# An AdaLN block with attention and experts: the experts' first layer as three float32r products

## The edit

The first layer's two operands are each split into a float32r half and a float32r rest, and FL becomes three products of float32r: high x high, low x high and high x low, twelve matmuls of 512 columns for a tile instead of four in f32. The halves of the weights are made for each tile in two buffers, two tiles ahead: ScalarE copies 128x1024 to `w1_high` twice (`round_w1`), VectorE subtracts into `w1_low` twice (`rest_w1`). The modulation moves from VectorE to ScalarE, which makes it twice, once rounded into `xT_high` and once in f32 into `xT` (four instructions of 128x128); VectorE subtracts into `xT_low` (`rest_x`). In ScalarE's order the modulation of tile t+1 and the copies for tile t+2 stand between the copy of `h` and the relus of tile t. FL waits for `xT_high_ready`, for `w1_rounded` and `w1_rest` once per k, and for `xT_ready` before the second product. The loops over tiles are written out on TensorE, ScalarE, VectorE and SP. To make room, `x_tile`, `h`, `hT`, `xT` and `y` become parts of `mixed`, which `experts` doesn't use otherwise. The last turning of rows, of a tile that doesn't exist, is no longer made, nor the load for it.

```diff
+        free = keep["mixed"][:].rearrange("p t d -> p (t d)")
+        h = free[:, 0:FF * P]
...
-        xT = sb("ex_xT", [P, KD, P], F32)
+        xT = free[:, 4 * FF * P:4 * FF * P + KD * P].rearrange("p (k q) -> p k q", k=KD)
+        xT_high = sb("ex_xT_high", [P, KD, P], F32R)
+        xT_low = sb("ex_xT_low", [P, KD, P], F32R)
+        w1_high = sb("ex_w1_high", [P, 2, KD, FF * P], F32R)
+        w1_low = sb("ex_w1_low", [P, 2, KD, FF * P], F32R)
...
-            def first_layer(tile):
-                e = pe.value_load(owner[0:1, bass.ds(tile, 1)], min_val=0, max_val=E - 1)
-                pe.wait_ge(xT_ready, tile + 2)
+            def first_layer(tile, u):
+                pe.wait_ge(xT_high_ready, tile + 1)
                 for i in range(HALVES):
 
                     pe.wait_ge(h_copied[i], tile + 1)
-                    for k in range(KD):
-                        ins = nc.tensor.matmul(ps_h[i][:], xT[:, k, :],
-                                               w1[:, bass.ds(e, 1), k, i * C:(i + 1) * C].rearrange(
-                                                   "p a f -> p (a f)"), start=k == 0, stop=k == KD - 1)
+                    cols = slice(i * C, (i + 1) * C)
+                    for n, (x_part, w) in enumerate(((xT_high, w1_high), (xT_low, w1_high), (xT_high, w1_low))):
+                        if i == 0 and n == 1:
+                            pe.wait_ge(xT_ready, tile + 2)
+                        for k in range(KD):
+                            if i == 0 and n == 0:
+                                pe.wait_ge(w1_rounded, tile * KD + k + 1)
+                            if i == 0 and n == 2:
+                                pe.wait_ge(w1_rest, tile * KD + k + 1)
+                            ins = nc.tensor.matmul(ps_h[i][:], x_part[:, k, :], w[:, u, k, cols],
+                                                   start=n == 0 and k == 0, stop=n == 2 and k == KD - 1)
                     ins.then_inc(hidden[i], 1)
...
-            over_queue(pe, tile_steps)
+            for tile in range(1, TILES):
+                tile_steps(tile, tile % 2)
...
+            def round_w1(tile):
+                u = tile % 2
+                if tile >= 2:
+                    act.wait_ge(hidden[HALVES - 1], tile - 1)
+                e = act.value_load(owner[0:1, bass.ds(tile, 1)], min_val=0, max_val=E - 1)
+                for k in range(KD):
+                    nc.scalar.copy(w1_high[:, u, k], w1[:, bass.ds(e, 1), k, :].rearrange("p a f -> p (a f)")
+                                   ).then_inc(w1_rounded, 1)
+
+            def modulate(tile):
+                act.wait_ge(x_turned, tile + 3)
+                if tile >= 1:
+                    act.wait_ge(hidden[HALVES - 1], tile)
+                    act.wait_ge(xT_ready, tile + 1)
+                for to, done in ((xT_high, xT_high_ready), (xT, xT_full)):
+                    for k in range(KD):
+                        ins = nc.scalar.activation(to[:, k, :], ps_x[:, k * P:(k + 1) * P], ACT.Identity,
+                                                   scale=mod_cols[:, 6 + k:7 + k], bias=mod_cols[:, 4 + k:5 + k])
+                    ins.then_inc(done, 1)
+
             def tile_steps(tile):
...
                 nc.scalar.copy(h[:, 0:C], ps_h[0][:]).then_inc(h_copied[0], 1)
+                if tile + 1 < TILES:
+                    modulate(tile + 1)
+                if tile + 2 < TILES:
+                    round_w1(tile + 2)
+                e = act.value_load(owner[0:1, bass.ds(tile, 1)], min_val=0, max_val=E - 1)
                 act.wait_ge(h_turned, tile + 1)
...
-            def modulate(tile):
-                dve.wait_ge(x_turned, tile + 3)
-                for k in range(KD):
-                    ins = nc.vector.tensor_scalar(xT[:, k, :], ps_x[:, k * P:(k + 1) * P], mod_cols[:, 6 + k:7 + k],
-                                                  mod_cols[:, 4 + k:5 + k], ALU.mult, ALU.add)
-                ins.then_inc(xT_ready, 1)
+            def rest_x(tile):
+                dve.wait_ge(xT_full, tile + 1)
+                nc.vector.tensor_tensor(xT_low[:], xT[:], xT_high[:], ALU.subtract).then_inc(xT_ready, 1)
+
+            def rest_w1(tile):
+                u = tile % 2
+                e = dve.value_load(owner[0:1, bass.ds(tile, 1)], min_val=0, max_val=E - 1)
+                for k in range(KD):
+                    dve.wait_ge(w1_rounded, tile * KD + k + 1)
+                    nc.vector.tensor_tensor(w1_low[:, u, k], w1[:, bass.ds(e, 1), k, :].rearrange("p a f -> p (a f)"),
+                                            w1_high[:, u, k], ALU.subtract).then_inc(w1_rest, 1)
...
+            def tile_steps(tile, u):
                 copy_hidden(tile)
-                modulate(tile + 1)
-                if not isinstance(tile, int) or tile + 1 < TILES:
+                if tile + 1 < TILES:
                     read_meta(tile + 1, 1 - u)
+                    rest_x(tile + 1)
+                if tile + 2 < TILES:
+                    rest_w1(tile + 2)
                 answer(tile - 1, 1 - u)
```

More of the change, by code:

```diff
@@ L1668, in experts @@
         gates, owner_of, spill = keep["gates"], keep["owner_of"], keep["spill"]
-        x_tile = sb("ex_x_tile", [P, 2, WIDTH], F32)
+        free = keep["mixed"][:].rearrange("p t d -> p (t d)")
+        h = free[:, 0:FF * P]
+        hT = free[:, FF * P:2 * FF * P].rearrange("p (f q) -> p f q", f=FF)
+        y = free[:, 2 * FF * P:2 * FF * P + 2 * D].rearrange("p (u d) -> p u d", u=2)
+        x_tile = free[:, 3 * FF * P:3 * FF * P + 2 * WIDTH].rearrange("p (u d) -> p u d", u=2)
         sign = sb("ex_sign", [P, 1], F32)
@@ L1676, in experts @@
         answer_to = sb("ex_answer_to", [P, TILES], U32)
-        xT = sb("ex_xT", [P, KD, P], F32)
-        h = sb("ex_h", [P, FF * P], F32)
-        hT = sb("ex_hT", [P, FF, P], F32)
-        y = sb("ex_y", [P, 2, D], F32)
+        xT = free[:, 4 * FF * P:4 * FF * P + KD * P].rearrange("p (k q) -> p k q", k=KD)
[3 more added lines that the diff above has]
+        w1_low = sb("ex_w1_low", [P, 2, KD, FF * P], F32R)
         ps_x = psum("ex_ps_x", [P, C], F32)
@@ L1688, in experts @@
         w2_in = sem("ex_w2_in")
+        w1_rounded = sem("ex_w1_rounded")
+        w1_rest = sem("ex_w1_rest")
+        xT_high_ready = sem("ex_xT_high_ready")
+        xT_full = sem("ex_xT_full")
         x_turned = sem("ex_x_turned")
@@ L1703, in experts @@
         block = ctx.enter_context(nc.Block())
[L1705 to L1709, removed]
         @block.sync
@@ L1717, in load @@
                 sp.wait_ge(x_turned, tile + 1)
-                if not isinstance(tile, int) or tile >= 2:
+                if tile >= 2:
                     sp.wait_ge(meta_read, tile - 1)
@@ L1726, in _ @@
                 sp.dma_start(w2[:, e], dram["W2"][e].rearrange("(f p) d -> p f d", p=P)).then_inc(w2_in, 16)
[L1727 to L1730, removed]
+            for tile in range(2, TILES):
+                load(tile, tile % 2)
             sp.wait_ge(y_added, 16 * TILES)
@@ L1790, in _ @@
             turn_rows(0, 0, 1)
-            first_layer(0)
+            first_layer(0, 0)
             pe.wait_ge(w2_in, 16 * 3)
@@ L1794, in _ @@
             turn_hidden(0)
-            def tile_steps(tile, u, it):
-                first_layer(tile)
-                turn_rows(tile + 1, 1 - u, it + 2)
+            def tile_steps(tile, u):
+                first_layer(tile, u)
+                if tile + 1 < TILES:
+                    turn_rows(tile + 1, 1 - u, (tile + 1) // 2 + 1)
                 second_layer(tile - 1, 1 - u)
                 turn_hidden(tile)
-            over_queue(pe, tile_steps)
+            for tile in range(1, TILES):
+                tile_steps(tile, tile % 2)
             second_layer(TILES - 1, (TILES - 1) % 2)
@@ L1808, in _ @@
             act.sem_inc(rectified, FF)
+            def round_w1(tile):
+                u = tile % 2
+                if tile >= 2:
+                    act.wait_ge(hidden[HALVES - 1], tile - 1)
[13 more added lines that the diff above has]
+                    ins.then_inc(done, 1)
             def tile_steps(tile):
-                e = act.value_load(owner[0:1, bass.ds(tile, 1)], min_val=0, max_val=E - 1)
                 act.wait_ge(meta_read, tile + 1)
@@ L1820, in tile_steps @@
                                          bias=b1[:, bass.ds(e * FF + f, 1)]).then_inc(rectified, 1)
-            tile_steps(0)
-            over_queue(act, lambda tile, u, it: tile_steps(tile))
+            act.wait_ge(keep["weights_in"], 16 * (1 + NC + E - 3))
+            round_w1(0)
+            modulate(0)
+            round_w1(1)
+            for tile in range(TILES):
+                tile_steps(tile)
         @block.vector
@@ L1829, in _ @@
             dve.sem_inc(y_ready, 2)
-            def modulate(tile):
-                dve.wait_ge(x_turned, tile + 3)
+            def rest_x(tile):
[4 more added lines that the diff above has]
```

(25 more changed lines are left out.)

1 line of the change is left out of this document (removed).

## What the kernel has to compute

```python
scores = x_flat @ gate_w + gate_b
topk_vals, topk_idx = jax.lax.top_k(scores, TOP_K)          # TOP_K = 2 of 8 experts
topk_probs = jax.nn.softmax(topk_vals, axis=-1)
combine = jnp.einsum('tk,tke->te', topk_probs, one_hot)
h = jax.nn.relu(jnp.einsum('td,edf->etf', x_flat, W1) + b1[:, None, :])   # 256 -> 1024
y = jnp.einsum('etf,efd->etd', h, W2) + b2[:, None, :]                     # 1024 -> 256
out = jnp.einsum('te,etd->td', combine, y)
```

## The kernel as it stood

| | |
|---|---|
| median of 3 runs | 2058.83 us (2058.4 to 2059.37) |
| profiled execution | 2059.94 us, span 2058.1 us from first to last instruction |
| TensorE busy, share of the span | 1825.8 us, 89% |
| ScalarE | 1336.0 us, 65% |
| VectorE | 465.4 us, 23% |
| GpSimd | 290.5 us, 14% |
| `experts` | from about 1453 us to the end |

### One profiled run, no edit

One profiled execution on the slowest core, in us unless ns is written; L12 is line 12 of the kernel. 1 busy time (PEld: TensorE's weight loads), 2 busy tenths in 40 slices (PEclk: granted clock), 3 DMA queues, 4 the chain that ended last, 5 costly groups with the idle time before them and its releaser, 6 DMA issues. The chain is left out here.

```text
span 2058.1 us, 47091 instructions
## 1 busy us (share of the span) xinstructions
PE 1825.8 (89%) x18425; PEld 948.7 (46%) x18426; DVE 465.4 (23%) x1368; ACT 1336.0 (65%) x1649; POOL 290.5 (14%) x333
## 2 busy tenths in 40 slices
PE   4944999999999989999999997674699999999995
PEld 3832333333333333333333332563376767676663
DVE  4954000000000000000000000545233333333331
ACT  3723899998999989999999997221233333333331
POOL 1000100001100011000111000456112121212111
PEclk8975999999999999999999999766799999999998
DMA  4464400004000040000000000962412221222223
GB/s 138 155 156 112 89 10 18 10 2 89 17 10 10 10 88 18 10 9 10 17 18 18 2 2 27 333 245 88 118 33 33 33 33 31 34 33 33 33 33 97
DMA packets 84274, 116.10 MB, mean 56 GB/s; under 512 B 9484, under 2 KB 76108, under 8 KB 83532
## 3 DMA queue, kind: packets, MB, share of 16 engines
q1 hardware_dynamic: 67064, 90.97, 15.8%
q0 software_dynamic: 13296, 17.80, 5.1%
q10 hardware_dynamic: 3760, 5.03, 0.9%
HBM read 73.03 MB, written 40.74 MB: 55 GB/s over the span
## 5 line engine op out<-in xcount | busy, mean ns | idle before, releaser
L1112 ACT ACTIVATE at_probs<-at_scores 128x1536 f32<-128x1536 f32 (+2 forms) x756 | 1022.5, 1436 | 55.5 <-PE at_scores L1013 50.2
L1013 PE MATMUL at_scores<-at_q_rows,kept_k_rows 99*32 99x512 bf16 (+3 forms) x9920 | 618.0, 362 | 32.8 <-ACT at_probs L1112 17.0
L1030 PE MATMUL at_out<-at_probs,kept_v 128*17 128x512 f32 (+3 forms) x4832 | 588.5, 566 | 5.0 <-DVE at_out_T L1125 4.7
L1013 PEld LDWEIGHTS at_scores<-at_q_rows,kept_k_rows 99*32 99x32 bf16 x9920 | 239.4, 96 | 557.4 <-ACT at_probs L1112 344.3
L1819 ACT ACTIVATE ex_hT<-ex_ps_hT,kept_b 128x128 f32<-128x128 f32 x568 | 154.1, 382 | 374.7 <-PE ex_ps_hT L1776 374.7
L1784 PE MATMUL ex_ps_y<-kept_w,ex_hT 128*128 x1136 | 258.7, 381 | 2.5 <-ACT ex_hT L1819 2.5
L1765 PE MATMUL ex_ps_h<-kept_w,ex_xT 128*128 x568 | 259.6, 600 | 1.0 <-DVE ex_xT L1834 0.9
L1125 DVE COPY at_out_T<-at_out 128x512 f32<-128x512 f32 x32 | 22.1, 692 | 969.7 <-PE at_out L1030 969.7
L1097 POOL TENSOR_SCALAR_AFFINE_SELECT at_probs<-at_probs 128x512 f32<-128x512 f32 (+2 forms) x156 | 83.0, 541 | 1006.8 <-ACT at_probs L1112 1004.9
L1784 PEld LDWEIGHTS ex_ps_y<-kept_w,ex_hT 128*128 128x128 f32 x1136 | 211.5, 191 | 28.8 <-issue 2.7
L1030 PEld LDWEIGHTS at_out<-at_probs,kept_v 128*17 128x17 f32 x4832 | 128.1, 98 | 129.9 <-DVE at_out_T L1125 20.2
(11 more groups left out here) (220 smaller groups left out, 965.3 us busy)
## 6 DMA issues: line engine op xcount, KB each, us to landing
kept_w<-in_W SPq DMA_DIRECT2D x16, 1024.0 KB, 10.8
ex_x_tile<-queue SPq DMA_DIRECT2D x72, 129.5 KB, 2.0
k_parts<-kparts SPq DMA_DIRECT2D x8, 768.0 KB, 3.7
q_parts<-qparts SPq DMA_DIRECT2D x8, 768.0 KB, 3.7
at_q_rows<-q_parts SPq DMA_DIRECT2D x32, 192.0 KB
kept_k_rows<-k_parts SPq DMA_DIRECT2D x4, 1120.0 KB
x_rows<-in_x SPq DMA_DIRECT2D x4, 1024.0 KB, 13.7
kept_k_rows<-k_parts SPq DMA_DIRECT2D x8, 512.0 KB
```

The lines of the kernel that those rows point to most:

```text
L1013: ins = nc.tensor.matmul(ps_s[b:b + CT, c % 2, at:at + part], k_rows[:, k + b:k + b + CT], q_rows[:, q:q + part], start=True, stop=True)
L1030: ins = nc.tensor.matmul(ps_o[h * CT:h * CT + HD + 1, first:C], v[:, kb, g * GH + h, :], probs[:, slot, column:column + width], start=i == ...
L1112: nc.scalar.activation(probs[:, c % RING, 0:width], ps_s[:, c % 2, 0:width], ACT.Exp).then_inc(exped, 1)
```

## On the chip

The kernel now needs 2.2% less time.

| | before | after |
|---|---|---|
| median | 2058.61 us of 4 runs (2056.51 to 2059.37) | 2012.61 us of 4 runs (2008.21 to 2015.3) |
| ratio | | 0.978 [0.9765, 0.9795] |
| profiled execution | 2059.94 us, span 2058.1 | 2015.3 us, span 2013.5 |

The kernel is 46 us faster; 2009 was forecast, in a range of 2005 to 2030. The steady tile went from 7.98 to 7.31 us where 7.26 was forecast.

A forecast was written before the change was run, and what follows sets the result against it. TensorE was taken to bound the kernel: 69 tiles x 0.72 = 49.7, with 0.3 at the start and 0.2 at the end 50.2 us less, taking the median from 2058.83 to 2008.6, rounded to 2009; range 2005 to 2030.

The forecast's parts named there:

- The tile, 7.26: Steady tile on TensorE: first layer 2.72 plus unchanged second layer and turnings 4.54, making 7.26 us, 0.72 less.
- nothing is lost between them: Float32r matmuls in attention_inputs: a dozen semaphore waits a chunk and straight-line code add no time between matmuls.
- the check of the chunk: In attention_inputs: 9.81 us less 5.45 for 24 float32r matmuls leaves 4.36 for transposes and f32 matmuls, priced at 4.33.
- ScalarE, 6.5 taken with ends 6.0 and 8.8: ScalarE's work per tile: relus 2.17, exp and copy 0.74, modulations 1.5, two copies 2.1; sum 6.5 us.
- The spares: ScalarE's slack per tile: 0.87 us before the relus can start, 0.32 between the relus' wake-up and the second layer.
- the ring: Dependent steps relu, wake, second layer, turning of hidden rows, relu: 6.95 us, still under the tile's 7.26.
- Start, 0.3, at most 0.5: Start of the stage: first second layer comes 0.3 us sooner, at most 0.5, since first relus queue behind ScalarE's copies.
- (a): Rival: ScalarE becomes the bound if its six new instructions cost over 0.8 us more; tile 7.5, 2026 us; chance 0.08.
- (b): Rival: VectorE becomes the bound, held up by scatters, small subtraction at upper end; tile 7.5, 2026 us; chance 0.02.
- (c): Rival: eight waits inside the first layer empty TensorE's pipe, 0.14 us each; tile 8.38, 2086 us, slower; chance 0.05.
- (d): Rival: Identity and Exp share no activation table; two 1.28 us loads a tile on ScalarE, 2135 us, slower; chance 0.03.
- (e): Rival: the first layer's products don't run as float32r here; counted as slower, chance 0.02.

The follow-up runs named there:

- e1: Changed kernel with its first layer put back to four f32 matmuls, halves, waits and straight code kept: 2057.11 us, ratio 1.0009.
- e2: Changed kernel with the halves of w1 made for the first two tiles only and used for all others: 2008.4 us, ratio 0.9763.
- e3: Changed kernel with the product low x high left out of the first layer, eight matmuls: 1989.73 us, ratio 0.9669.
- e8: Changed kernel without the product low x high, second layer one tile later with a second hT buffer: 1949.15 us, ratio 0.9456.
- e5: Changed kernel with two more copies of 128x1024 a tile on ScalarE, behind its casts: 2047.35 us, ratio 0.995.
- e4: Changed kernel with one more copy of 128x1024 a tile on ScalarE, behind its casts: 2014.35 us, ratio 0.9782.
- e6: Changed kernel with two extra VectorE subtractions of 128x512 behind the answer, when GpSimd scatters: 2009.7 us, 1 run.
- e0: The changed kernel once more, unaltered: 2012.91 us, ratio 0.9769.
- e7: Changed kernel with its start reordered: later wait for w2, tile 0's xT_low before other subtractions, its relus before tile 2's copies: 2010.54 us, ratio 0.9769.

## Afterwards

### Why the prediction was right, point by point

- **TensorE stays the bound; the rest is cover.** Right: the windows are full; e1, without the new FL, loses the whole gain, and e2, without most of the added work, gains nothing in the tile.
- **The tile, 7.26.** Mis-sized by 0.045: 7.307. Over 69 tiles this is 3.1 us; less the 0.3 that the start gave beyond its forecast (SL(0) comes 17.71 after TR(0) where it was 18.34), it is nearly all that separates the forecast gain of 50.2 from the 47.3 that the traces show in the stage (TR(0) to the end, 1455.85 to 2058.1 and 1458.53 to 2013.5). The step that failed is "nothing is lost between them", with which FL became "12 x 0.227 = 2.72" beside an unchanged 4.54: TH to TR in 0.87 + 2.72 = 3.59, where 3.63 came. The pace of 0.227 was right (e3, e8). What was left out is the way from f32 transposes into float32r matmuls: FL starts 0.79 after TH, not 0.87, but its first two pairs take 0.55 and 0.47, the last 0.45, and FL 2.84 in all. The kernel before does the same in the chunk of the earlier trace rows, where eight transposes from 65.26 on are followed by the twelve matmuls of `project` for q and by `values`:

```profile
66.05 0.70 PE L345 MATMUL ps_q<-hT_high,wq_high 128*128 128x512 f32 x2
...
66.60 0.63 PE L345 MATMUL ps_q<-hT_high,wq_low 128*128 128x512 f32 x2
...
68.89 3.61 PE L356 MATMUL ps_v<-wv,hT 128*128 128x256 f32 x16
```

From 65.26 to 68.89 it is 3.63 there too, 0.79 and 2.84, with a first pair of 0.55, and nothing of the new work runs beside it. So the 0.04 comes with this sequence and not with the new waits, copies or subtractions, and e2 agrees. It could have been read ahead; the check of the chunk had a remainder of that size, 4.36 against 4.33, which was taken for nothing. Why the first matmuls behind the transposes are slower, no run shows.

- **ScalarE, 6.5 taken with ends 6.0 and 8.8.** 6.17 by busy time, 5.93 by e5. The modulations take 1.39 (1710.35 to 1711.74, the four and their gaps) against 1.5, a cast 1.06 against 1.05. The spares: 1.04 ahead of the relus against 0.87, and 0.35 (1709.80 to 1710.15) ahead of SL against 0.32. That these are two different limits e3 and e5 showed: a shorter FL meets the ring first, more work for ScalarE fills ScalarE.
- **VectorE, 5.2.** 69.56% of 7.31 is 5.1. The small subtraction took 0.42 against 0.4, the large ones 1.22 as in the earlier trace rows.
- **Start, 0.3, at most 0.5.** 0.53 (6.33 against 6.86), just beyond the most that was allowed for, with the relus behind the copies as the last to come, as the prediction had it.
- **The rivals.** (a) didn't come and lies one copy away (e4, e5). (b) didn't: subtractions and scatter don't meet, and where e6 makes them meet VectorE isn't held and GpSimd takes 0.2 more. (c) didn't: no FL row of the steady tiles has idle time, e1 has these waits at the tile of before, and e2 has half of them fewer at the tile of the changed kernel. (d) didn't: one table load in the whole stage, at 1462.63, and the Identity and Exp of every later tile without another; the Trainium skill (ScalarE: Activation LUTs, Table sets: the hidden batching unit), which has identity in every set, agrees with that. (e) didn't: the casts write fp32r, and FL's rows carry the pace of the earlier trace rows.
- **The median, 2009.** 2012.61: 3 of the 3.6 us are the tile's 0.05, the rest is inside the spread of the stage's start.

### What to carry to other kernels

Where one engine is full and the others fill less than half, work that shortens its instructions is paid for in the others' idle time; cost each of them against the new, shorter period, and cost the ring of dependent steps beside them, since it can bind while no engine is full (e3). A pace from a settled stretch leaves out the way into it: price a sequence by a stretch with the same neighbours where a trace has one (here the turning and `project`, 3.63 together), and take a small remainder in a check, once for every tile, as a term. To see whether a gain was eaten by what was added, run the additions without the gain.

### What the runs showed of the hardware

- A float32r matmul of 128x512 paces at 0.227 us (e3 and e8 against the changed kernel). Eight f32 transposes with twelve of them behind take 3.63, in the changed kernel and in `attention_inputs` of the kernel before: 0.04 more than 0.87 for the transposes ahead of f32 matmuls and twelve times the pace.
- ScalarE's work of a tile, 6.17 us by the windows' busy share, took 5.93 when it was full (e5): the busy time was an upper bound.
- A scatter on GpSimd beside VectorE's subtractions took 0.2 us more (1758 ns against 1561), and the two subtractions 1.29, about what one of twice the columns takes (1.22; e6).
- The last SL, behind 2.45 us in which TensorE idled, took 5.40 in the changed kernel and 3.72 in e2, with the same idle time. The windows over it, of the changed kernel and of e2, show the granted clock at 0.68, a mean over both levels (1.2 and 2.4 GHz), and at 1.00 (2.4 GHz); in the 6 us of work before the idle time it was 1.00 in both. Of the other kernels with this idle time, that of before, e0, e1, e5, e6 and e7 are like the first (5.37 to 5.40), e3 and e4 like the second (3.71); why it fell in some and not in others stays open.

```profile
1987.26:1992.66 5.40, 5.40 (x16) 4.08 (x16) 0.00 (x0) 0.00 (x0) 0.00 (x0) 0.68 0.22 24
```

```profile
1980.92:1984.60 3.68, 3.68 (x16) 2.95 (x16) 0.00 (x0) 0.00 (x0) 0.00 (x0) 1.00 0.30 36
```

- SL takes 0.09 longer to its TH when it starts from an idle TensorE: 3.55 (e3, 1708.72 to 1712.27) against 3.46 (1710.15 to 1713.61).
